# Graph attention on one core: weighed values go through PSUM, decays through SBUF, and TensorE picks one row in every group

### Which function is being tuned?

```python
# a convolution of the second network; the third has the same core, with a bias per edge type
alpha = jnp.sum(q[dst] * k[src], axis=-1) * SCALE          # 8 heads of 16 channels
m = jax.ops.segment_max(alpha, dst, num_segments=N)
a = jnp.exp(alpha - m[dst])
denom = jax.ops.segment_sum(a, dst, num_segments=N)
a = a / denom[dst]
msg = v[src] * a[:, :, None]
out = jax.ops.segment_sum(msg, dst, num_segments=N)
```

### What was edited?

The weighed values `msg` move from two SBUF buffers to one PSUM buffer (the one that held the decays), and the decays `dB` move from one PSUM buffer to two in SBUF. With two buffers, ScalarE computes the decays together with the other two exponentials of a group. `WIDE` gives the picks of the four groups of a loop in an attention pass: TensorE now picks a row in each, GpSimd fetches six rows in each, and the PSUM bank of a pick goes by `s % 2`.

```diff
-WIDE = [1, 0, 1, 0]
+WIDE = [1, 1, 1, 1]
...
-        msg = [work[:, GD + b * GS:GD + (b + 1) * GS] for b in range(2)]
+        dB = [work[:, GD + b * GS:GD + (b + 1) * GS] for b in range(2)]
...
-        dB = banks_ps[:, 0:GS]
+        msg = banks_ps[:, 0:GS]
...
-                v.wait_ge(s_weigh, g * 3 + (weigh_base[k] + 2))
+                v.wait_ge(s_weigh, g * 3 + (weigh_base[k] + 3))
...
-                chain(v.tensor_tensor(by_edge(msg[b]).rearrange("p j (h c) -> p j h c", c=CH), vals, wts,
+                chain(v.tensor_tensor(by_edge(msg).rearrange("p j (h c) -> p j h c", c=CH), vals, wts,
                                       ALU.mult))
...
-                v.wait_ge(s_weigh, g * 3 + (weigh_base[k] + 3))
-                chain(v.tensor_tensor_scan(OS[b], dB, msg[b], 0.0, ALU.mult, ALU.add))
+                chain(v.tensor_tensor_scan(OS[b], dB[b], msg, 0.0, ALU.mult, ALU.add))
...
                 act.activation(LA[b][:, :, 1:GROUP + 1], DE[:, b, 1, :, :], ACT.Exp).then_inc(s_weigh, 1)
-
-            def decay(b):
-
-                act.activation(dB.rearrange("p (h c t) -> p h c t", h=HEADS, c=CH)[:, :, :, 1:GROUP + 1],
+                act.activation(dB[b].rearrange("p (h c t) -> p h c t", h=HEADS, c=CH)[:, :, :, 1:GROUP + 1],
...
-                act.copy(column(msg[to], 0), column(OS[1 - to], GROUP)).then_inc(s_on, 1)
+                act.copy(column(msg, 0), column(OS[1 - to], GROUP)).then_inc(s_on, 1)
...
                     carry_on(s, 1 - s % 2)
-                    decay(1 - s % 2)
...
-                    act.copy(ring[:, s, GROUP - 1, :], wide_bank[s // 2]).then_inc(s_whole, 1)
+                    act.copy(ring[:, s, GROUP - 1, :], wide_bank[s % 2]).then_inc(s_whole, 1)
...
-                    if s // 2 in last_in:
-
-                        pe.wait_ge(s_whole, last_in[s // 2])
-                    last_in[s // 2] = pick_number(k, it, s) + 1
+                    if s % 2 in last_in:
+
+                        pe.wait_ge(s_whole, last_in[s % 2])
+                    last_in[s % 2] = pick_number(k, it, s) + 1
```

More of the change, by code:

```diff
@@ L1358, in att_pass @@
                 weigh(k, 0, 0)
-                decay(0)
                 lay_queries(k, 0, 1, 1, far)
@@ L1584, in pick_wide @@
                     pe.wait_ge(s_back8[s], kept_loads(k, it, s))
-                    if s // 2 in last_in:
-                        pe.wait_ge(s_whole, last_in[s // 2])
-                    last_in[s // 2] = pick_number(k, it, s) + 1
+                    if s % 2 in last_in:
+                        pe.wait_ge(s_whole, last_in[s % 2])
+                    last_in[s % 2] = pick_number(k, it, s) + 1
                     for t in range(NB):
                         for a, part in enumerate(split_at[k]):
-                            ins = pe.matmul(wide_bank[s // 2], hot_wide[n % 2][:, t, :], part[:, t, :],
+                            ins = pe.matmul(wide_bank[s % 2], hot_wide[n % 2][:, t, :], part[:, t, :],
                                             start=(t == 0 and a == 0), stop=(t == NB - 1 and a == 2))
```

### What did one profiled run look like?

One profiled execution on the slowest core, in us unless ns is written; L12 is line 12 of the kernel. 1 busy time (PEld: TensorE's weight loads), 2 busy tenths in 40 slices (PEclk: granted clock), 3 DMA queues, 4 the chain that ended last, 5 costly groups with the idle time before them and its releaser, 6 DMA issues.

```text
span 6944.5 us, 86140 instructions
## 1 busy us (share of the span) xinstructions
PE 4665.1 (67%) x29235; PEld 3086.8 (44%) x29235; DVE 5117.3 (74%) x9344; ACT 2600.1 (37%) x6303; POOL 4959.1 (71%) x5102
## 2 busy tenths in 40 slices
PE   4767659999756655356555445555546999778997
PEld 2444435555444444234444324444433555445554
DVE  7676747666689999889999989999985444444443
ACT  3444422222256666546666645555541000000000
POOL 6777767777477777667777757777746777777776
PEclk9888879999877777677777767777768999889998
DMA  4444436666455665455555545555534666556664
GB/s 139 158 160 160 157 117 198 204 199 205 135 174 184 188 188 184 149 174 186 188 185 187 175 127 183 179 181 178 182 98 146 209 209 207 168 166 206 212 204 154
DMA packets 464203, 1216.35 MB, mean 175 GB/s; under 512 B 109489, under 2 KB 142271, under 8 KB 463752
## 3 DMA queue, kind: packets, MB, share of 16 engines
q1 hardware_dynamic: 263180, 721.75, 30.1%
q0 software_dynamic: 200576, 489.04, 25.0%
HBM read 736.73 MB, written 473.62 MB: 174 GB/s over the span
## 4 chain that ended last, share of the span: by engine, by line
DVE 43%; POOL 25%; issue 12%; DMA 7%; ACT 7%; PE 5%; DVEq 0%; POOLq 0%; SPq 0%; ACTq 0%
POOL arena L1921 25%; DVE work L884 11%; DVE work L879 8%; DMA arena<-table,near_idx 6%; DVE pair_ps L843 4%; DVE UA L845 4%; DVE pair_ps L838 4%; ACT outs L1316 3%; DVE outs L746 2%; PE banks_ps L1575 1%; DVE MS L849 1%; DVE LS L874 1%; PE banks_ps L1522 1%; DVE DE L853 1%; ACT banks_ps L1300 1%
## 5 line engine op out<-in xcount | busy, mean ns | idle before, releaser
L1921 POOL DMA_INDIRECT arena<-table,near_idx x4732 | 4611.2, 974 | 1596.0 <-issue 1383.4
L1575 PE MATMUL banks_ps<-arena,work 128*128 128x384 bf16 x6750 | 1170.8, 332 | 193.7 <-DMA work<-kept_hots 192.7
L746 DVE SCALAR_TENSOR_TENSOR outs<-outs,fence,arena 128x128 f32<-128x128 f32 x1568 | 553.5, 353 | 886.8 <-DMA arena<-table,near_idx 839.3
L1575 PEld LDWEIGHTS banks_ps<-arena,work 128*128 128x128 fp8e4 (+1 forms) x6750 | 653.8, 99 | 680.8 <-DMA work<-kept_hots 169.0
L746 DVE SCALAR_TENSOR_TENSOR outs<-outs,same,arena 128x128 f32<-128x128 f32 x1568 | 543.7, 347 | 539.4 <-DMA arena<-table,near_idx 523.5
L1259 ACT COPY near_idx<-src_i 128x7 int32<-128x7 int32 x784 | 151.1, 194 | 1836.6 <-DVE outs L746 1829.8
L884 DVE TENSOR_TENSOR_SCAN work<-banks_ps,work 128x1024 f32<-128x1024 f32 x336 | 769.5, 2290 | 11.5
L1591 PE MATMUL banks_ps<-H,hot_small 128*128 128x256 bf16 x1350 | 425.3, 315 | 433.9 <-DMA hot_small<-kept_hots 407.3
L1591 PE MATMUL banks_ps<-H,hot_both 128*128 128x256 bf16 x1350 | 422.5, 313 | 369.8 <-DMA hot_both<-kept_hots 369.8
L1591 PE MATMUL banks_ps<-arena,hot_small 128*128 128x256 bf16 x2025 | 634.1, 313 | 0.0
L1591 PE MATMUL banks_ps<-arena,hot_both 128*128 128x256 bf16 x2025 | 631.2, 312 | 0.0
(11 more groups left out here) (266 smaller groups left out, 8175.7 us busy)
## 6 DMA issues: line engine op xcount, KB each, us to landing
rows_plain<-outs SPq DMA_DIRECT2D x448, 448.0 KB
work<-kept_hots SPq DMA_DIRECT2D x432, 400.0 KB, 5.4
rows_att<-outs SPq DMA_DIRECT2D x336, 504.0 KB
arena<-table,near_idx POOLq DMA_INDIRECT x4732
kept_hots<-hot_small SPq DMA_DIRECT2D x162, 400.0 KB
hot_small<-kept_hots SPq DMA_DIRECT2D x81, 400.0 KB, 4.7
hot_both<-kept_hots SPq DMA_DIRECT2D x81, 400.0 KB, 4.6
table<-arena SPq DMA_DIRECT2D x18, 512.0 KB, 3.0
```

Source lines behind the costliest of these rows:

```text
L746: v.scalar_tensor_tensor(out_plain[:, s, j, :], prev, flags[:, bass.ds(first + j, 1)], row, *ops).then_inc(s_agg, 1)
L1575: ins = pe.matmul(pick_bank[u], hot[:, t, :], parts3[:, :, t, :], start=(t == 0), stop=(t == NB - 1))
L1921: pool.indirect_dma_start(dst, None, tab, bass.IndirectOffsetOnAxis(ap=idx, axis=0))\
```

### How long did it take before?

| | |
|---|---|
| median of three runs | 6947.75 us (6946.63 to 6953.52) |
| the profiled execution | 6946.16 us |
| its span in the profile | 6944.5 us |
| VectorE busy | 5117.3 us (74%) |
| GpSimd busy | 4959.1 us (71%) |
| TensorE matmul busy | 4665.1 us (67%) |
| ScalarE busy | 2600.1 us (37%) |
| chain that ended last | VectorE 43%, GpSimd 25%, issue 12% |

### Did it help?

Change in run time: -3.1%.

The changed kernel takes 6732.38 us (median of eight runs, 6729.87 to 6735.58), the kernel before 6949.03 us in the same comparison. The ratio is 0.9689, with a 95% interval of 0.9678 to 0.9700: about 217 us or 3.1% less. The profiled execution has a span of 6736.4 us.

What follows compares the result with a forecast made beforehand. With VectorE at 8.16 and GpSimd at 8.13 us, TensorE was to bound the group at 8.3 to 8.4 us; about 0.45 us in each of 336 groups saves 150 us, giving 6795 us, between 6715 and 6950.

Steps and rivals of the forecast that it cites:

- VectorE's chain bounds the attention passes, with GpSimd close behind: Attention passes: VectorE takes 8.83 us a group almost without pause, GpSimd 8.75 us, so a shorter chain pays only with both relieved.
- The stride of eight elements in SBUF makes the product long, and PSUM takes the stride at the plain rate: Weighing product on VectorE: 1.78 us against 1.10 for the score product; in PSUM the chain falls by 0.67 to 8.16 us.
- The running sum takes as long with its inputs exchanged, and the decays only come earlier: VectorE's scan keeps its time with inputs exchanged; ScalarE's decays only come earlier, off the path.
- GpSimd falls to 8.13 us a group: GpSimd in the attention passes: 6.5 DMAs a group, 8.13 us instead of 8.75.
- TensorE becomes the longest engine and makes the group 8.3 to 8.4 us, so 150 us are saved: Attention groups: a pick takes some 8.3 us at full clock, plus handovers; about 0.45 us saved in each of 336 groups.
- My upper case: Attention passes: up to 225 us saved if TensorE keeps pace with VectorE.
- The way to a slower kernel: TensorE's picks: still waiting for one-hot loads at low clock, 9.8 us each sets the group; near 7250 us, slower 0.15.

### Why was the prediction right, and where its size was off?

The main cause of the outcome is VectorE's weighing product, which fell from 1.78 to 1.10 us once its strided output lay in PSUM, together with the DMA in every second group that GpSimd no longer issues. VectorE's chain went from 8.83 to 8.15 us a group (9.13 to 8.45 in the last pass) in 336 groups. The three attention passes became 215.8 us shorter in the profiled executions, and the kernel about 217 us faster by its medians, where 150 us had been forecast. Neither half does it alone. With the weighed values in PSUM and the picks as before the kernel took 6883.72 us (64 us less), with a pick in every group and the weighed values still in SBUF 6958.67 us (about 11 us more), with both 6732.38 us.

- *VectorE's chain bounds the attention passes, with GpSimd close behind.* Right. With a pick in every group but the long product, GpSimd had time over and the group stayed at 8.84 us. With the short product but the picks as before, the bound moved to GpSimd's 14 DMAs of 1.25 us for two groups, 8.75 us a group by that sum and 8.72 to 8.74 measured.
- *The stride of eight elements in SBUF makes the product long, and PSUM takes the stride at the plain rate.* Right; no row of before could show the second half. The product took 1.10 us into PSUM at that stride, and 1.09 us into SBUF when it was written side by side. The Trainium skill, "Advanced Engine Details and Errata", section "Memory Cachelines", says that SBUF wants at least two accesses in a line of 16 bytes and that an access which changes the line each time pays. A stride of eight fp32 elements is 32 bytes, so the trace agrees, with 1.78 against 1.09 us.
- *The running sum takes as long with its inputs exchanged, and the decays only come earlier.* Right: 2290 ns before and 2286 after, and no wait ahead of it.
- *GpSimd falls to 8.13 us a group.* Right: 8.14 us, level with VectorE in the first two passes.
- *TensorE becomes the longest engine and makes the group 8.3 to 8.4 us, so 150 us are saved.* This is the term that was mis-sized. TensorE did become the longest engine, at 8.19 us a pick, but that is the time from one pick's start to the next. I had taken 8.3 us, counted from the first matmul's start to the last one's end, and added handovers. Counted in that way a pick takes 8.35 us in the changed kernel too; only, the next one starts 0.11 us after the start of the last matmul, beside it, and no handover comes on top. Nor does the longest engine set the pace here: the 0.04 us by which each pick falls behind VectorE's 8.15 add up to less than a group in a pass. With two thirds of the matmuls in a pick the kernel was not faster but about 10 us slower (6742.12 us). The forecast also took all three passes as alike, while the last, whose chain has one more instruction, needs 8.45 us of VectorE even now, so TensorE has time over there. The saving is therefore VectorE's, 0.64 us a group (215.8 / 336), and not the 0.45 that I gave it. The chain itself became 0.68 us shorter; most of the difference is longer waits of VectorE for fetched rows (38.7 us against 25.1), the longest of them at the start of a pass. My upper case, 225 us if TensorE keeps pace, was nearly the one that came, so the time lies near the low end of the range and not in its middle.
- *The way to a slower kernel, that each pick still waits for its one-hot load and starts at the low clock.* It did not come. In 400 us of the first attention pass TensorE waited 164.8 us for these loads before and not at all after, and its granted clock rose from about 0.8 to 1.00. That clock bought nothing by itself: with half the picks, a clock of 0.83 and the seventh fetch simply left out where TensorE makes no row, the kernel took 6727.32 us.

### What carries over to other kernels?

When two engines are nearly level, a gain on one is worth only the gap to the other, here 64 of 217 us, until the other is relieved as well; so work out the time per loop of each engine, its issue pauses included, before shortening one. A VectorE instruction that takes more than another of equal element count is worth a look at the stride of its output, and a layout that one side must write with a stride may belong in PSUM. An engine at 100% is not yet the bound: see whether anyone waits for it, and how far ahead it runs.

### What did the runs show of the hardware that was not expected?

VectorE's write at a stride of eight fp32 elements costs nothing in PSUM: 1096 ns for 896 elements, against 1099 for a contiguous product into PSUM and 1087 for one into SBUF. The Trainium skill, "Advanced Engine Details and Errata", section "Memory Cachelines", gives PSUM shorter lines than SBUF, 8 bytes, and says that any non-contiguous access slows matmuls. Of matmuls no run here shows anything; for a write of VectorE the trace does not show such a cost.

TensorE ran matmuls without a break at a granted clock of 1.00 through the first two attention passes, in every 100 us window that lies wholly inside one, with 919 matmuls of 256 columns counted in each.
